# A ninth slot for the input tiles, and the input's loads and stores in four runs instead of six

### Which function is being tuned?

```python
def reference(embeddings):                       # (2048, 27, 128) float32
    interactions = einsum('bfd,bgd->bfg', embeddings, embeddings)
    i, j = triu_indices(27, k=1)
    flat_interactions = interactions[:, i, j]    # (2048, 351)
    flat_embeddings = embeddings.reshape(2048, -1)  # (2048, 3456)
    return concatenate([flat_embeddings, flat_interactions], axis=1)
```

### What does the change do?

A ninth slot is added, with its own two semaphores. Tile 8 alone uses it; tiles 0 to 7 use slots 0 to 7 as before, and tiles 9 to 15 slots 1 to 7. The order in SyncE's queue becomes: loads 0 to 8; stores 1 to 7; loads 9 to 15; stores 0 and 8 to 15. The conditions of a load into a used slot are the same as before. TensorE waits for tile 8 on the new slot's semaphore; the rest of the compute is untouched.

```diff
--- before.py
+++ after.py
@@ -52,7 +52,8 @@
             return ctx.enter_context(nc.semaphore(name))
 
         ident = sb("ident", [P, P])
-        tile_x = [sb(f"tile_x{s}", [P, feats, dim]) for s in range(slots)]
+
+        tile_x = [sb(f"tile_x{s}", [P, feats, dim]) for s in range(slots + 1)]
         xT = [sb(f"xT{s}", [P, P, feats]) for s in range(2)]
         gram = sb("gram", [used, SUPER * groups, firsts])
         pairs = [sb(f"pairs{s}", [P, GROUP, n_pairs]) for s in range(2)]
@@ -66,8 +67,8 @@
         tile0_part = [sem(f"tile0_part{u}") for u in range(units)]
 
         tile1_half = sem("tile1_half")
-        x_loaded = [sem(f"x_loaded{s}") for s in range(slots)]
-        x_stored = [sem(f"x_stored{s}") for s in range(slots)]
+        x_loaded = [sem(f"x_loaded{s}") for s in range(slots + 1)]
+        x_stored = [sem(f"x_stored{s}") for s in range(slots + 1)]
         tr_filled = sem("tr_filled")
         tr_copied = [sem(f"tr_copied{s}") for s in range(2)]
         gram_filled = sem("gram_filled")
@@ -102,6 +103,9 @@
             mid = f0 + (f1 - f0) // 2
             return (f0, mid), (mid, f1)
 
+        def slot_of(t):
+            return slots if t == slots else t % slots
+
         def rows(ap, t):
             return ap[bass.ds(t * P, P)]
 
@@ -114,18 +118,22 @@
         @block.sync
         def _(sp):
             def load(t):
-                sp.dma_start(tile_x[t % slots][:], rows(x, t)).then_inc(x_loaded[t % slots], 16)
+                if t > slots:
+
+                    sp.wait_ge(tr_filled, filled(tr_fill(t - slots, units - 1)))
+                    sp.wait_ge(x_stored[slot_of(t)], 16)
+                sp.dma_start(tile_x[slot_of(t)][:], rows(x, t)).then_inc(x_loaded[slot_of(t)], 16)
 
             def store(t):
                 if t == 0:
                     for u in range(units):
                         sp.wait_ge(tile0_part[u], 16)
                 else:
-                    sp.wait_ge(x_loaded[t % slots], 16 * (t // slots) + (0 if t % slots == 0 else 16))
+                    sp.wait_ge(x_loaded[slot_of(t)], 32 if t > slots else 16)
                     if t == 1:
                         sp.wait_ge(tile1_half, 16)
                 dst = rows(out, t)[:, 0:flat].rearrange("p (f d) -> p f d", f=feats)
-                sp.dma_start(dst, tile_x[t % slots][:]).then_inc(x_stored[t % slots], 16)
+                sp.dma_start(dst, tile_x[slot_of(t)][:]).then_inc(x_stored[slot_of(t)], 16)
 
             for u in range(units):
                 f0, f1 = tr_cut[u], tr_cut[u + 1]
@@ -133,16 +141,14 @@
             for h, landed in enumerate((x_loaded[1], tile1_half)):
                 f0, f1 = half_cut[h], half_cut[h + 1]
                 sp.dma_start(tile_x[1][:, f0:f1, :], x[P:2 * P, f0:f1, :]).then_inc(landed, 16)
-            for t in range(2, slots):
+            for t in range(2, slots + 1):
                 load(t)
-            for t0 in range(0, tiles - slots, SUPER):
-                for t in range(t0, t0 + SUPER):
-                    store(t)
-                for t in range(t0, t0 + SUPER):
-                    sp.wait_ge(tr_filled, filled(tr_fill(t, units - 1)))
-                    sp.wait_ge(x_stored[t % slots], 16 * (t // slots + 1))
-                    load(t + slots)
-            for t in range(tiles - slots, tiles):
+            for t in range(1, slots):
+                store(t)
+            for t in range(slots + 1, tiles):
+                load(t)
+            store(0)
+            for t in range(slots, tiles):
                 store(t)
             for u in (units - 2, units - 1):
                 wait_fill_copied(sp, turn_fill(supers - 1, u))
@@ -151,8 +157,8 @@
                 sp.wait_ge(pairs_stored[s], 32 * (supers // 2 - s))
             sp.wait_ge(steered, 16 * 2 * (supers - 1))
             sp.wait_ge(last_pairs_stored, 16)
-            for s in range(slots):
-                sp.wait_ge(x_stored[s], 16 * ((tiles - s + slots - 1) // slots))
+            for s in range(slots + 1):
+                sp.wait_ge(x_stored[s], 32 if 0 < s < slots else 16)
 
         @block.gpsimd
         def _(pool):
@@ -195,8 +201,7 @@
             def transpose_next(slot, m, g, r, i):
 
                 if g == 0:
-
-                    pe.wait_ge(x_loaded[slot], 16 if slot == 0 else 16 * r + 16)
+                    pe.wait_ge(x_loaded[slot], 16 if slot == slots else 16 * r + 16)
                 elif slot == 1:
                     pe.wait_ge(tile1_half, 16)
                 for u in (2 * g, 2 * g + 1):
@@ -249,7 +254,7 @@
                                     transpose_next(SUPER + m + 1, m, g, r, i)
                                 else:
                                     with pe.If(r == 0):
-                                        transpose_next(0, m, g, r, i)
+                                        transpose_next(slots, m, g, r, i)
                             if m == 0 and g == 0:
                                 with pe.If(i == 0):
 
```

### Where does the old version spend its time?

The page is one execution under the profiler, slowest core; times in us unless marked ns, Lnnn a source line. Parts: engine busy times, 40 slices in busy tenths (PEclk is TensorE's granted clock), DMA queues, the critical chain, the costliest instruction groups (busy, mean ns, idle before and its releaser), DMA issues.

```text
span 147.5 us, 5826 instructions
## 1 busy us (share of the span) xinstructions
PE 124.9 (85%) x2584; PEld 115.3 (78%) x2584; DVE 74.3 (50%) x179; ACT 69.7 (47%) x152; POOL 8.2 (6%) x18
## 2 busy tenths in 40 slices
PE   0899594967587999999998999999998999999640
PEld 0898594956576899989997899999987999999540
DVE  4144634327163646656563663746556566563540
ACT  3153370633353715565647337375565265644420
POOL 3000000000000033000000060000000400000000
PEclk9999999999999999999999999999999999999998
DMA  5999999999999999999999999999999999999965
GB/s 143 398 436 440 417 424 417 432 431 357 427 424 427 409 430 418 424 426 436 424 416 431 420 420 424 414 436 420 435 420 427 420 416 389 417 410 420 431 265 199
DMA packets 6633, 59.63 MB, mean 404 GB/s; under 512 B 961, under 2 KB 1497, under 8 KB 2784
## 3 DMA queue, kind: packets, MB, share of 16 engines
q1 hardware_dynamic: 5712, 57.34, 93.4%
q0 software_dynamic: 912, 2.16, 3.9%
HBM read 28.31 MB, written 31.19 MB: 403 GB/s over the span
## 4 chain that ended last, share of the span: by engine, by line
PE 81%; issue 7%; ACT 3%; DVE 3%; DMA 2%; DVEq 0%
PE gram_ps L216 38%; PE tr_ps L192 35%; PE tr_ps L232 8%; DMA tile_x<-in_x_dram 2%; DVE pairs L316 2%; ACT gram L299 1%; ACT xT L270 1%; ACT gram L294 1%; DVE gram L282 0%; ACT gram L278 0%; DVEq L47 0%; DVEq L309 0%
## 5 line engine op out<-in xcount | busy, mean ns | idle before, releaser
L192 PE MATMUL tr_ps<-ident,tile_x 128*128 128x128 f32 x432 | 56.8, 285 | 9.1 <-issue 4.5
L216 PE MATMUL gram_ps<-xT 128*53 128x52 f32 x2048 | 57.9, 214 | 5.6 <-issue 5.5
L216 PEld LDWEIGHTS gram_ps<-xT 128*53 128x53 f32 x2048 | 53.5, 129 | 11.2 <-issue 10.8
L192 PEld LDWEIGHTS tr_ps<-ident,tile_x 128*128 128x128 f32 x432 | 49.3, 146 | 11.4 <-issue 9.9
L270 ACT COPY xT<-tr_ps 128x512 f32<-128x512 f32 x64 | 39.3, 640 | 38.6 <-PE tr_ps L192 38.0
L270 DVE COPY xT<-tr_ps 128x384 f32<-128x384 f32 x64 | 34.6, 558 | 37.5 <-PE tr_ps L192 35.0
L294 DVE COPY gram<-gram_ps 117x416 f32<-117x416 f32 x16 | 9.5, 592 | 22.3 <-PE gram_ps L216 22.3
L299 DVE COPY gram<-gram_ps 26x416 f32<-26x416 f32 x32 | 18.7, 584 | 0.8
L294 ACT COPY gram<-gram_ps 117x416 f32<-117x416 f32 x15 | 7.6, 505 | 22.0 <-PE gram_ps L216 22.0
L232 PE MATMUL tr_ps<-ident,gram 117*128 117x117 f32 x104 | 14.0, 285 | 2.5 <-DVE gram L282 1.3
L232 PEld LDWEIGHTS tr_ps<-ident,gram 117*128 117x128 f32 x104 | 12.6, 207 | 4.0 <-DVE pairs L316 1.5
(11 more groups left out here) (5 smaller groups left out, 0.6 us busy)
## 6 DMA issues: line engine op xcount, KB each, us to landing
out_dram<-tile_x SPq DMA_DIRECT2D x16, 1728.0 KB, 34.4
tile_x<-in_x_dram SPq DMA_DIRECT2D x14, 1728.0 KB, 18.4
out_dram<-pairs POOLq DMA_DIRECT2D x3, 658.1 KB, 12.3
tile_x<-in_x_dram SPq DMA_DIRECT2D x3, 448.0 KB, 4.2
tile_x<-in_x_dram SPq DMA_DIRECT2D x1, 896.0 KB, 7.5
tile_x<-in_x_dram SPq DMA_DIRECT2D x1, 832.0 KB, 9.0
out_dram<-pairs SPq DMA_DIRECT2D x1, 702.0 KB, 4.3
tile_x<-in_x_dram SPq DMA_DIRECT2D x1, 384.0 KB, 5.7
```

What stands on the lines that cost most here:

```text
L192: last = nc.tensor.transpose(tr_ps[fill % 2][:, half, f - f0, :], tile_x[slot][:, f, :], ident[:])
L216: last = nc.tensor.matmul(gram_ps[g][HALF_ROW * h:HALF_ROW * h + half_rows, q, 0:half_cols], two.rearrange("p b f -> p (b f)")[:, 1:HALF * ...
```

### What were the times without the change?

| What | Value |
|---|---|
| time, median of 3 runs (lowest to highest) | 149.5 us (149.25 to 149.56) |
| time of the profiled execution | 149.34 us |
| its span, first to last instruction | 147.5 us |
| TensorE (PE) busy | 124.9 us, 85% of the span |
| TensorE's mean granted clock | 0.996 of full speed |
| VectorE (DVE), ScalarE (ACT) busy | 74.3 us, 69.7 us |
| bytes moved by DMA, mean rate | 59.63 MB, 404 GB/s |

### What happened to the run time?

The edit cost 1.4% of the run time.

The changed kernel takes 151.59 us (median of 7 runs, 151.16 to 152.63), the kernel before 149.5 us beside it: a ratio of 1.014, 95% interval 1.0111 to 1.0168. The profiled execution of the changed kernel took 152.63 us (span 150.8 us), 1 us over its median; so the traces differ by 3.3 us where the medians differ by 2.1 us.

A forecast was written before the change was run, and what follows sets the result against it. TensorE's chain, 81% of the span, was taken to bound the kernel, with the stream of x ending nearly together. 149.5 - 0.1 (last landing) - 0.2 (TensorE gaps) = 149.2 us, range 148.4 to 150.0.

The forecast's parts named there:

- the chain waits for the stream only at the start: TensorE's chain: DMA only 2% of it; tile 9 lands near 72 us, wanted at 80 us; about 0.1 us gained at the end.
- Two turns fewer: SyncE's queue: runs of x cut from six to four, so the stream may end 0.5 to 1 us sooner.
- each dip: DMA rate near the first turn, 33 to 37 us: 357 against 420 GB/s, about 0.55 us for one such dip.
- The gap on TensorE at 36 us: TensorE idle 2.39 us in or beside the first turn; turn comes about 4 us later; 0.2 us gain counted.
- The slower side: A gap meets the moved turn and nine final stores delay the last pairs: together about 0.8 us, 150.3 us; chance of slower 0.21.

### Why was the prediction wrong?

The prediction was 149.2 us, a little faster, with a range of 148.4 to 150.0 us; measured were 151.59 us.

**The main cause.** The long run of seven stores ahead of load 9 does two things at once. It brings tile 9 later than TensorE wants it: the load, the 17th transfer of x, lands at 80.56 us, and TensorE, ready at 77.40 us, begins only at 80.76 us, a wait of 3.36 us which leaves its chain 2.09 us behind. And the stream is slower at the end of that run: 396 instead of 425 GB/s from 56 to 80 us, 0.70 MB or 1.7 us, so that the last pairs, in the same queue, land 5.5 instead of 4.3 us after their issue. Either lateness alone leaves a loss. Without the wait the kernel still took 151.48 us (ratio to the kernel before 1.0118, 1.0043 to 1.0194). With the wait, but the stream cut short by its last store, it took 150.93 us (1.0082, 1.0045 to 1.012), and without both 149.56 us (0.9946, 0.9898 to 0.9994). With the ninth slot but the runs cut to four and three stores both latenesses were gone, and the time was that of the kernel before (149.81 us, ratio 0.9999, 0.9964 to 1.0035).

**The step that failed first.** The prediction said that the chain waits for the stream only at the start "and stays so", because tile 9 lands near 72 us and is wanted at 80 us. Both ends of that margin were wrong. It was wanted at 77.4 us: TensorE transposes a tile while it multiplies the one before it, so nine sixteenths of the compute is too late a mark; in the kernel before, TensorE was ready for it at 78.03 us and began at 78.67 us. And it landed at 80.56 us. The 72 us were 17 transfers of 1.77 MB, 30.1 MB, at 420 GB/s from the span's first moment. By 80.56 us the changed kernel had moved 32.2 MB (280 GB/s in the first 8 us, 421 up to 56 us, 396 up to 80 us, then 429). Worked out at 420 GB/s, the slow start costs 2.7 us, the slow stretch from 56 to 80 us 1.4 us, and the 2.1 MB that went beside those 17 transfers 5.0 us. 0.72 MB of these are the first super-tile's pairs, from GpSimd's queue, and 0.1 MB are instructions. SyncE's own queue (q1) had moved 31.38 MB by then, so the other 1.30 MB are parts of transfers queued behind load 9 (queue, packets, MB and share of the 16 DMA engines' time, from 0 to 80.56 us):

```profile
q1 hardware_dynamic: 3118, 31.38, 95.2%
q0 software_dynamic: 336, 0.72, 2.5%
```

A margin of 8 us, from a mean rate and a share of the compute, was really -3.2 us.

Whole transfers of SyncE's queue landed in the order of their issue: load 9 was issued at 47.33 us, behind six stores that had not landed, and landed at 80.56 us, after the last of them (at 74.88 us at the latest, when the load that waits for it was issued). The Trainium skill, "DMA: Bandwidth & Descriptors", section "Queues, rings and completion order", says that each DMA engine takes the descriptors of a ring in their order; the trace agrees for whole transfers (74.88 before 80.56 us). One more store ahead of load 9 bears this out: the wait grew from 3.36 to 6.88 us and the time to 156.75 us.

**The second step that failed.** A turn is where SyncE's queue changes from loads to stores or back. Two turns fewer were to let the stream end 0.5 to 1 us sooner, at 0.55 us for each dip. The stream ended some 2 us later instead: its rate fell to 229 GB/s in the stretch from 142 to 143 us before the change, and to 194 GB/s from 144 to 145 us after it. The number of turns was not what counted. The kernel before has five turns, and its 40 slices show one dip as deep as 357 GB/s and one of 389 GB/s; so the dip at the first turn was no price for each of them. After runs of seven or eight stores the stretch from 72 to 80 us moved 365 to 380 GB/s in four kernels (the changed one, the one without the wait, the one with one more store ahead, the one with eight slots and long runs); with runs of three or four stores it was 427 GB/s (the kernel before) and 423 GB/s (the ninth slot with six runs).

Why a long run of stores loses so much, in part already while it lasts (390 to 396 GB/s from 56 to 64 us), stays open. For the earlier part the traces hold a hint. Going by the queue's order and the bytes moved up to then, the first two stores of pairs in the kernel before go out beside loads of x and the third beside stores of x; in the changed kernel the first goes out beside stores too. The stretches in which most of the first, second and third store of pairs moves, in the kernel before and in the changed one (stretch, its us, busy us of PE, PEld, DVE, ACT, POOL, granted clock, DMA share, GB/s):

```profile
56.00:64.00 8.00, 8.00 (x202) 7.38 (x202) 5.20 (x10) 4.83 (x9) 0.60 (x2) 1.00 1.01 423
88.00:96.00 8.00, 8.00 (x204) 7.49 (x199) 4.65 (x9) 4.10 (x8) 0.00 (x0) 1.00 1.00 421
120.00:128.00 8.00, 8.00 (x174) 7.49 (x170) 4.03 (x8) 4.99 (x10) 0.00 (x0) 1.00 1.01 402
```

```profile
56.00:64.00 8.00, 8.00 (x212) 7.49 (x208) 4.91 (x9) 4.20 (x8) 0.00 (x0) 1.00 1.00 396
88.00:96.00 8.00, 8.00 (x168) 7.47 (x167) 5.18 (x10) 4.40 (x8) 1.75 (x4) 1.00 1.00 412
120.00:128.00 8.00, 8.00 (x195) 7.38 (x194) 5.18 (x10) 5.09 (x9) 0.27 (x1) 1.00 1.00 394
```

The rate is 394 to 402 GB/s where pairs and stores of x move together and 412 to 423 GB/s where pairs move beside loads. That would fit a loss by the pairs beside the stores and not by the length of the run as such, but no kernel without the store of pairs was run, and from 72 to 80 us no pairs move at all, so the larger loss there is not explained by it.

**What was right, and what was luck.** The gap on TensorE at 36 us was to shrink, for a gain of 0.2 us; it went from 2.39 to 1.56 us, and TensorE was 0.63 us ahead at 75.61 us. That the later turn did it is not shown: in other kernels with the same order up to there the gap was 1.56 to 2.42 us, and the one without the wait and without the last store began tile 9 at 78.82 us, 0.15 us behind the kernel before. The slower side was named, with the last pairs queued behind the nine stores at the end, but as a matter of 0.8 us and without the wait; and the nine stores are not the reason, since the kernel with the same nine and runs of four and three ahead of them took 149.81 us. And the ninth slot does what its place suggests: with eight slots the same long runs cost 11.1 us (160.65 us), with nine 2.1 us.

### What carries over to other kernels?

In a queue whose transfers land in their order, a longer run of stores moves every load behind it back by the whole run. Work out for the first load behind it when it lands, by counting all bytes that move up to then (the start's lower rate, the other queues, and parts of transfers queued behind it), and when its reader, which may work a tile ahead, will ask for it. Where compute and a transfer queue end nearly together, look at both: each can hold the time up alone, and taking one lateness away may show almost nothing (0.1 us here) until the other is gone. A turn between loads and stores is not a cost to be counted by its number; look at the rate by stretches.

### What did the runs show of the hardware beyond that?

A long wait can cost TensorE more than its own length. With the eight slots and long runs, TensorE stood idle for 8.85 us before tile 8; the granted clock fell with it, and the next 14 transposes took 3.24 us against 1.74 us at 1.00 (2.4 GHz). The stretches of that kernel (columns as above):

```profile
64.00:72.00 8.00, 7.46 (x187) 6.88 (x183) 4.32 (x8) 4.43 (x8) 0.00 (x0) 1.00 1.04 402
72.00:80.00 8.00, 0.00 (x0) 0.00 (x0) 0.00 (x0) 1.00 (x3) 0.00 (x0) 0.72 0.95 368
80.00:88.00 8.00, 7.69 (x99) 7.14 (x101) 2.72 (x5) 2.07 (x4) 0.00 (x0) 0.64 1.01 430
88.00:96.00 8.00, 7.18 (x120) 6.53 (x118) 4.49 (x21) 4.71 (x16) 0.00 (x0) 1.00 1.01 432
```

The granted clock of a stretch is a mean of its two levels here, 1.00 (2.4 GHz) and 0.50 (1.2 GHz). The 14 transposes took 1.50 us longer than at 1.00, and the 64 Gram products behind them 1.04 us (2.82 against 1.78 us):

```profile
83.48 2.82 PE L216 MATMUL gram_ps<-xT 128*53 128x52 f32 x64
```

With the wait of 8.85 us that makes 11.4 us, by which the spans of the two traces differ (158.9 and 147.5 us). In the kernel with one more store ahead of load 9, after its wait of 6.88 us, the granted clock was 0.53 from 80 to 88 us and the transposes took 3.25 us. The wait of 3.36 us in the changed kernel was followed by no such fall: its granted clock was 1.00 from 72 to 88 us.
